# A gated scan, attention output and feed-forward kernel: the first step's bias as a TensorE product, fewer warm-up pairs, one mix moved

## The diff under test

The bias of step 0 no longer goes through GpSimd. The row of bout is loaded into partition 0 of a tile that was set to zero, and a product with a matrix of ones puts it into the attention bank, where the attention products of step 0 then add to it. A second such product spreads the row over 128 partitions into a free part of Wg's bank, and ScalarE copies it out for the other steps' bias. Three warm-up pairs stand in front of the first logits in place of five, one in place of two ahead of attn(0, 0), one in place of two behind attn(0, 1), and none ahead of k_prod(0, 0). wg_rows comes between the two halves of the first logits. On VectorE, mix(0, 0, 0), k's first, comes directly behind mix(0, 1, 0), r's first, ahead of both dots of step 3.

```diff
+        bias_row = sb("bias_row", [P, 2, C])
+        ones = sb("ones", [P, P])
...
@@ gpsimd
             def bias_rows():
-                pool.wait_ge(s_bout, 16)
+                pool.wait_ge(s_bias, 1)
                 gp.tensor_copy(bias_tiles[:, :, :], bias[:, :, :].to_broadcast([P, TILES, C])).then_inc(s_bias_tiles, 1)
-
-            def bias_first(p):
-                pool.wait_ge(s_bout, 16)
-                pool.wait_ge(s_x[0], 16)
-                tile = x_tok[0][:, tiles(p), :]
-                gp.tensor_tensor(tile, tile, bias[:, :, :].to_broadcast([P, 2, C]), ALU.add).then_inc(s_bias_first, 1)
...
-            bias_rows(); gated(0, 1); bias_first(0); bias_first(1); add_bias(1); small1(0, 0); gated(1, 0)
+            gated(0, 1); bias_rows(); add_bias(1); small1(0, 0); gated(1, 0); gated(1, 1); small1(0, 1)
...
@@ scalar
+            def bias_copy():
+                act.wait_ge(s_bias_spread, 1)
+                sc.activation(bias[:, 0, :], wg_bank[:, C:2 * C], ACT.Copy).then_inc(s_bias, 1)
...
-            act.dma_start(bias[:, 0, :], bout.rearrange("(a n) -> a n", a=1).to_broadcast([P, C])).then_inc(s_bout, 16)
+            act.wait_ge(s_row_zero, 1)
+            act.dma_start(bias_row[0:1, :, :], bout.rearrange("(a b n) -> a b n", a=1, b=1).to_broadcast([1, 2, C])).then_inc(s_bout, 16)
...
-            gate_all(0, 0); decay(0, 0); gate_all(0, 1); decay(0, 1); gate_all(1); weight_high(0); decay(1)
+            gate_all(0, 0); decay(0, 0); gate_all(0, 1); bias_copy(); decay(0, 1); gate_all(1); weight_high(0)
...
@@ vector
             def dot(s, p):
                 dve.wait_ge(s_wg, 1)
+                if s == len(WIDE_LOGITS):
+
+                    dve.wait_ge(s_bias, 1)
...
             def res1(s, p):
                 dve.wait_ge(s_attn, upto(s, p + 1))
                 if s == FIRST:
-                    dve.wait_ge(s_bias_first, p + 1)
+                    dve.wait_ge(s_x[0], 16)
...
+            v.memset(bias_row[:, :, :], 0.0).then_inc(s_row_zero, 1)
+            v.memset(ones[:, :], 1.0).then_inc(s_ones, 1)
...
-            stats1(0, 1); scan(1, 0); scan(1, 1); mix(0, 1, 0); dot(3, 0); mix(0, 0, 0); dot(3, 1); res1(1, 0)
+            stats1(0, 1); scan(1, 0); scan(1, 1); mix(0, 1, 0); mix(0, 0, 0); dot(3, 0); dot(3, 1); res1(1, 0)
...
@@ tensor
+            def bias_spread():
+                pe.wait_ge(s_ones, 1)
+                pe.wait_ge(s_bout, 16)
+                t.matmul(wg_bank[:, C:2 * C], ones[:, :], bias_row[:, 0, :], start=True, stop=True).then_inc(s_bias_spread, 1)
+
+            def bias_first(p):
+
+                pe.wait_ge(s_ones, 1)
+                pe.wait_ge(s_bout, 16)
+                if p == 1:
+                    pe.wait_ge(s_res1, 1)
+                t.matmul(attn_bank[:, :], ones[:, :], flat(bias_row), start=True, stop=False)
...
-                                            start=(n == 0 and h == 0), stop=(n == len(parts) - 1 and h == HALVES - 1))
+                                            start=(s != FIRST and n == 0 and h == 0),
+                                            stop=((s != FIRST or k % 2 == 1) and n == len(parts) - 1 and h == HALVES - 1))
...
-            keep_warm(); keep_warm(); keep_warm(); keep_warm(); keep_warm(); logits(0, 0); logits(0, 1)
-            keep_warm(); keep_warm(); attn(0, 0); logits(1); wg_rows(); attn(0, 1); keep_warm(); keep_warm()
+            keep_warm(); keep_warm(); keep_warm(); logits(0, 0); wg_rows(); logits(0, 1); bias_spread()
+            bias_first(0); keep_warm(); attn(0, 0); logits(1); bias_first(1); attn(0, 1); keep_warm()
             transpose_y(0, 0); keep_warm(); keep_warm(); keep_warm(); spread(2); attn(1, 0); transpose_y(0, 1)
-            keep_warm(); k_prod(0, 0); attn(1, 1); spread(3); r_prod(0, 0); v_prod(0, 0); attn(2, 0)
+            k_prod(0, 0); attn(1, 1); spread(3); r_prod(0, 0); v_prod(0, 0); attn(2, 0); k_prod(0, 1)
...
```

More of the change, by code:

```diff
@@ L129, in build @@
         s_bias_tiles = sem("s_bias_tiles")
-        s_bias_first = sem("s_bias_first")
+        s_ones = sem("s_ones")
+        s_row_zero = sem("s_row_zero")
+        s_bias_spread = sem("s_bias_spread")
+        s_bias = sem("s_bias")
         s_high = [sem(f"s_high{n}") for n in range(3)]
@@ L354, in _ @@
             pool.wait_ge(s_const, 2)
-            bias_rows(); gated(0, 1); bias_first(0); bias_first(1); add_bias(1); small1(0, 0); gated(1, 0)
[L356 to L365, removed]
+            gated(0, 1); bias_rows(); add_bias(1); small1(0, 0); gated(1, 0); gated(1, 1); small1(0, 1)
+            weight_low(0); add_bias(2); gated(2, 0); gated(2, 1); hid_low(2, 0); hid_low(2, 1); small1(1)
+            gated(3, 0); gated(3, 1); weight_low(1); add_bias(3); add_bias(4); hid_low(3, 0); hid_low(3, 1)
+            res2(0, 0); small1(2); gated(4, 0); gated(4, 1); add_bias(5); res2(0, 1); weight_low(2)
+            hid_low(4, 0); hid_low(4, 1); small1(3); gated(5, 0); add_bias(6); gated(5, 1); res2(1, 0)
+            res2(1, 1); hid_low(5, 0); hid_low(5, 1); small2(0); gated(6, 0); small1(4); res2(2, 0); add_bias(7)
+            gated(6, 1); res2(2, 1); small2(1); hid_low(6, 0); hid_low(6, 1); r_low(4, 0); small1(5)
+            r_low(4, 1); res2(3, 0); gated(7, 0); gated(7, 1); res2(3, 1); small2(2); hid_low(7, 0); r_low(5, 0)
+            small1(6); r_low(5, 1); res2(4, 0); small2(3); res2(4, 1); hid_low(7, 1); small1(7, 0); r_low(6, 0)
+            r_low(6, 1); small1(7, 1); small2(4); res2(5, 0); res2(5, 1); res2(6, 0); small2(5); res2(6, 1)
+            small2(6); small2(7, 0); small2_tile(2); small2_tile(3)
         @block.scalar
@@ L501, in _ @@
[L501 to L520, removed]
@@ L521, in _ @@
-            norm2(5, 0); relu(7, 1); square(7, 1); norm2(5, 1); sig_r(7, 1); norm2(6, 0); norm2(6, 1)
-            norm2(7, 0); norm2(7, 1)
+            gate_all(0, 0); decay(0, 0); gate_all(0, 1); bias_copy(); decay(0, 1); gate_all(1); weight_high(0)
+            decay(1); norm1(0, 0); norm1(0, 1); gate_cols(2); shift(0, 0); norm1(0, 2); gate_all(2); norm1(0, 3)
+            decay(2); gate_cols(3); shift(0, 1); hid_high(2, 0); relu(0, 0); hid_high(2, 1); square(0, 0)
+            weight_high(1); gate_all(3); decay(3); sig_r(0, 0); weight_high(2); norm1(1, 0); norm1(1, 1)
@@ new lines, in _ @@
+            relu(0, 1); shift(1, 0); hid_high(3, 0); sig_r(0, 1); gate_cols(4); square(0, 1); hid_high(3, 1)
+            shift(1, 1); carry(2); mixed_high(1, 0); gate_all(4); mixed_high(1, 1); decay(4); norm1(2, 0)
+            sig_r(1, 0); norm1(2, 1); gate_cols(5); relu(1, 0); hid_high(4, 0); relu(1, 1); sig_r(1, 1)
+            square(1, 0); square(1, 1); hid_high(4, 1); shift(2, 0); gate_all(5); shift(2, 1); mixed_high(2, 0)
+            decay(5); norm1(3, 0); mixed_high(2, 1); norm1(3, 1); sig_r(2, 0); gate_cols(6); hid_high(5, 0)
@@ new lines, in _ @@
+            carry(3); hid_high(5, 1); shift(3, 0); relu(2, 0); relu(2, 1); gate_all(6); square(2, 0)
+            sig_r(2, 1); square(2, 1); mixed_high(3, 0); shift(3, 1); norm2(0, 0); decay(6); mixed_high(3, 1)
+            gate_cols(7); norm1(4, 0); norm1(4, 1); sig_r(3, 0); carry(4); hid_high(6, 0); norm2(0, 1)
+            shift(4, 0); relu(3, 0); hid_high(6, 1); sig_r(3, 1); relu(3, 1); square(3, 0); square(3, 1)
+            shift(4, 1); gate_all(7); carry(5); mixed_high(4, 0); decay(7); norm1(5, 0); norm1(5, 1)
@@ new lines, in _ @@
+            mixed_high(4, 1); norm2(1, 0); sig_r(4, 0); norm2(1, 1); shift(5, 0); relu(4, 0); hid_high(7, 0)
+            relu(4, 1); sig_r(4, 1); square(4, 0); square(4, 1); shift(5, 1); mixed_high(5, 0); norm2(2, 0)
+            norm2(2, 1); norm1(6, 0); carry(6); mixed_high(5, 1); norm1(6, 1); carry(7); hid_high(7, 1)
+            sig_r(5, 0); sig_r(5, 1); shift(6, 0); shift(6, 1); relu(5, 0); relu(5, 1); square(5, 0)
+            square(5, 1); mixed_high(6, 0); norm2(3, 0); mixed_high(6, 1); norm2(3, 1); norm1(7, 0); sig_r(6, 0)
@@ L524, in _ @@
+            norm1(7, 2); shift(7, 0); sig_r(6, 1); relu(6, 0); relu(6, 1); mixed_high(7, 0); square(6, 0)
+            square(6, 1); shift(7, 1); norm2(4, 0); relu(7, 0); mixed_high(7, 1); norm2(4, 1); square(7, 0)
+            sig_r(7, 0); norm2(5, 0); relu(7, 1); square(7, 1); norm2(5, 1); sig_r(7, 1); norm2(6, 0)
+            norm2(6, 1); norm2(7, 0); norm2(7, 1)
         @block.vector
@@ L864, in _ @@
             pe.wait_ge(s_ident, 1)
-            keep_warm(); keep_warm(); keep_warm(); keep_warm(); keep_warm(); logits(0, 0); logits(0, 1)
-            keep_warm(); keep_warm(); attn(0, 0); logits(1); wg_rows(); attn(0, 1); keep_warm(); keep_warm()
+            keep_warm(); keep_warm(); keep_warm(); logits(0, 0); wg_rows(); logits(0, 1); bias_spread()
+            bias_first(0); keep_warm(); attn(0, 0); logits(1); bias_first(1); attn(0, 1); keep_warm()
             transpose_y(0, 0); keep_warm(); keep_warm(); keep_warm(); spread(2); attn(1, 0); transpose_y(0, 1)
```

(7 more changed lines are left out.)

## The computation

```python
g = sigmoid(x @ Wg[0] + bg[0])                       # one gate for each token
h[t] = (1 - g[t]) * h[t-1] + g[t] * x[t]             # scan over time
x = layernorm(x + h @ Wout.T + bout)
x_prev = x shifted by one token
xr = mu_r * x + (1 - mu_r) * x_prev
xk = mu_k * x + (1 - mu_k) * x_prev
r = sigmoid(xr @ W_r.T)
k_act = square(relu(xk @ W_k.T))
x = layernorm(x + r * (k_act @ W_v.T))
```

## Baseline

| what | value |
|---|---|
| time, median of 3 runs (lowest to highest) | 137.18 us (137.07 to 137.74) |
| the profiled execution, its own time | 136.94 us |
| its span in the profile | 134.9 us |
| busy share of the span: PE, DVE, ACT, POOL | 92%, 81%, 77%, 76% |
| share of the chain of waits: PE, POOL, DMA, DVE | 81%, 6%, 4%, 3% |
| mean granted TensorE clock | 0.987 of full speed |
| rate of the DMA engines from 6 to 9 us | 357 GB/s |

### One profiled run, no edit

One profiled execution on the slowest core, in us unless ns is written; L12 is line 12 of the kernel. 1 busy time (PEld: TensorE's weight loads), 2 busy tenths in 40 slices (PEclk: granted clock), 3 DMA queues, 4 the chain that ended last, 5 costly groups with the idle time before them and its releaser, 6 DMA issues.

```text
span 134.9 us, 2438 instructions
## 1 busy us (share of the span) xinstructions
PE 123.7 (92%) x722; PEld 110.0 (82%) x722; DVE 109.5 (81%) x210; ACT 103.6 (77%) x208; POOL 102.1 (76%) x143
## 2 busy tenths in 40 slices
PE   5959969999999999999999999999989899999920
PEld 5856859889999899889988999898988798989810
DVE  0087797999989997999998989899969966594791
ACT  3040765996887988999997999799977979995680
POOL 2068999479998998969898988987879720877561
PEclk9999999999999999999999999999999999999995
DMA  3899999995699270440009200030400040004237
GB/s 102 210 361 363 359 274 360 312 312 192 168 208 213 63 136 0 78 83 0 0 2 207 104 0 2 31 129 0 155 0 0 5 155 0 0 0 165 85 133 249
DMA packets 13325, 17.59 MB, mean 130 GB/s; under 512 B 768, under 2 KB 10624, under 8 KB 13312
## 3 DMA queue, kind: packets, MB, share of 16 engines
q1 hardware_dynamic: 12016, 13.63, 29.9%
q0 software_dynamic: 1008, 3.67, 14.7%
q10 hardware_dynamic: 288, 0.13, 0.6%
HBM read 9.57 MB, written 4.19 MB: 102 GB/s over the span
## 4 chain that ended last, share of the span: by engine, by line
PE 81%; POOL 6%; DMA 4%; DVE 3%; issue 2%; ACT 1%; POOLq 0%; SPq 0%; DVEq 0%
PE v_bank L847 20%; PE y_bank L836 19%; PE attn_bank L764 15%; PE k_bank L793 8%; DMA x_chan<-xT 4%; PE k_bank L816 4%; PE y_bank L782 4%; PE k_bank L803 3%; PE k_bank L811 2%; PE gate_bank L746 2%; POOL gx L292 2%; POOL x_tok L270 2%; DVE hidden L575 1%; PE y_bank L779 1%; PE k_bank L732 1%
## 5 line engine op out<-in xcount | busy, mean ns | idle before, releaser
L847 PE MATMUL v_bank<-wv,k_act 128*128 128x256 f32 x120 | 28.5, 381 | 0.5 <-issue 0.5
L847 PEld LDWEIGHTS v_bank<-wv,k_act 128*128 128x128 f32 x120 | 22.0, 190 | 3.5 <-issue 0.9
L333 POOL TENSOR_TENSOR o_tok<-o_tok,y_tok 128x512 f32<-128x512 f32 x14 | 18.4, 1321 | 2.3 <-DVE o_tok L646 2.3
L836 PE MATMUL y_bank<-wr,mixed_r 128*128 128x256 f32 x80 | 18.9, 380 | 0.0
L292 POOL TENSOR_TENSOR gx<-x_chan,gate_wide 128x512 f32<-128x512 f32 x14 | 18.6, 1359 | 0.3 <-issue 0.3
L318 POOL TENSOR_TENSOR norm<-norm,minus_half 128x4 f32<-128x4 f32 (+1 forms) x18 | 16.8, 932 | 1.5
L446 ACT ACTIVATE shifted<-y_bank,one_minus_mu 128x512 f32<-128x512 f32 x24 | 15.0, 686 | 3.6 <-PE y_bank L782 3.6
L299 POOL TENSOR_TENSOR hidden_lo<-hidden,hidden_hi 128x512 fp32r<-128x512 f32 x12 | 15.8, 1331 | 2.0 <-ACT hidden_hi L411 1.9
L836 PEld LDWEIGHTS y_bank<-wr,mixed_r 128*128 128x128 f32 x80 | 14.8, 190 | 1.9
L489 ACT ACTIVATE o_tok<-o_tok,norm 128x256 f32<-128x256 f32 x28 | 15.0, 596 | 1.4 <-POOL norm L322 1.4
L575 DVE TENSOR_TENSOR_SCAN hidden<-gate_bank,hidden,gx 128x512 f32<-128x512 f32 x12 | 14.9, 1268 | 0.0
(11 more groups left out here) (105 smaller groups left out, 316.8 us busy)
## 6 DMA issues: line engine op xcount, KB each, us to landing
x_tok<-x SPq DMA_DIRECT2D x8, 512.0 KB, 8.8
x_chan<-xT SPq DMA_DIRECT2D x7, 512.0 KB, 9.5
x_tok<-bias_tiles POOLq DMA_DIRECT2D x7, 512.0 KB, 5.2
out<-o_tok SPq DMA_DIRECT2D x7, 512.0 KB, 3.0
x_chan<-xT SPq DMA_DIRECT2D x2, 256.0 KB, 4.5
wout<-WoutT SPq DMA_DIRECT2D x1, 256.0 KB, 6.1
wk<-WkT SPq DMA_DIRECT2D x1, 256.0 KB, 8.6
wr<-WrT SPq DMA_DIRECT2D x1, 256.0 KB, 9.0
```

The lines of the kernel that those rows point to most:

```text
L333: gp.tensor_tensor(pair(o_tok[s % ROW_BUFS], p), pair(o_tok[s % ROW_BUFS], p), pair(y_tok[s % ROW_BUFS], p), ALU.add).then_inc(s_res2, 1)
L836: last = t.matmul(y_bank[p][:, (k % 2) * C:(k % 2 + 1) * C], part[:, h, k * P:(k + 1) * P], w[:, h, :], start=(n == 0 and h == 0), stop=(n ...
L847: last = t.matmul(v_bank[:, (k % 2) * C:(k % 2 + 1) * C], k_act[s % 2][:, h, k * P:(k + 1) * P], wv[:, h, :], start=(h == 0), stop=(h == H ...
```

## Measured

Faster: a run takes 0.8% less time than it did.

The changed kernel took 136.12 us (median of 15 executions, 135.25 to 138.03) against 137.12 us for the kernel before: a ratio of 0.992, 95% interval 0.9897 to 0.9942, or 1.0 us. Run again later, the same kernel took 136.65 us (12 executions) against 137.06 (0.9973, 0.995 to 0.9996), or 0.4 us. All ratios leave out executions over 1.5% slower than the fastest of the same kernel as a slower state: two of these 15, and two and three of 12 where pair and mix, and the pair alone, were put back at the end.

The account below looks back on a forecast made before the run. From 20 us to 129 us the chain of waits was taken to be almost all TensorE. Gains of 0.45 us (warm-up pair) and 0.2 us (earlier loads) summed to 0.65 us, giving 136.5 us, range 135.9 to 137.2.

Parts of the forecast that it names:

- TensorE is back to back behind the scan, so the pair counts in full: Behind the second step's scan: removing the warm-up pair, with k's mix directly behind r's, wins the full 0.45 us.
- GpSimd's bias additions gain little: Before 20 us: little follows from GpSimd losing its bias additions; VectorE waits for the third step's load until 14.82.
- the loads come 0.2 us sooner, at most 0.36: Opening loads: dropping the 128 KB broadcast frees 0.36 us at 357 GB/s; 0.2 us of it was counted.
- the bias product ahead of the second attention product cancels against the earlier first logits: TensorE's front: the bias product pushes the second attention product from 14.13 by about 0.7 us; earlier first logits cancel this.
- The way to the other side: Front: with six warm-up products the clock could rise later, attention starts about 1 us later, 137.7 us; slower given 0.15.

## Afterwards

### Why the prediction was right in its time, and where its steps were off

The forecast was 136.5 us (135.9 to 137.2), a gain of 0.65 us made up of 0.45 for the warm-up pair ahead of k's first product and 0.2 for earlier loads. The measured 136.12 us lies inside the range; the gain was 1.0 us, and 0.4 when the same kernel was run again.

The main cause has two parts. One is the place behind the second step's scan: with only the pair taken out and k's mix moved in the kernel before, the time fell from 137.12 to 136.41 us (ratio 0.9949), the surest part of the gain. The other is the broadcast of the bias that is no longer loaded. Loaded again, unread, in the changed kernel, it left 136.66 us (0.9947), just what pair and mix give alone, so without the earlier loads the rest of the change is worth nothing measurable. This second part is shown by the loads and the spans (134.8 us on the mean with the broadcast, 134.1 without), not by the time alone, which lies between the two measurements of the changed kernel. Here "the opening" is all up to TensorE going on behind the second step's scan, and "the stretch" is from there to the first r product.

- **That TensorE is back to back behind the scan, so the pair counts in full.** This held: with only the pair put back in the changed kernel, the stretch grew from 6.68 to 7.13 us, 0.45. In the time this loss is not clear of the scatter: with pair and mix both put back the changed kernel took 135.74 us in four executions and 137.13 in twelve later ones. The term was too small, though. VectorE also reached the second step's residual 0.7 us sooner once k's mix stood ahead of the dots (22.95 for 23.66 us with the two edits alone), so the scan of step 2 no longer held TensorE, and the stretch fell by 0.67.
- **That GpSimd's bias additions gain little.** This held for GpSimd's time in the changed kernel: with two such additions done again, unread, it took 135.94 us (0.9915). They filled time in which GpSimd waits for step 1's x, and cost 0.15 us in the stretch. It is not so everywhere: with the row loaded but the additions and the five pairs in front kept, the second step's scan waited 0.43 us for GpSimd, behind those additions.
- **That the loads come 0.2 us sooner, at most 0.36.** This is the mis-sized term. It was worked out as bytes over the rate that the DMA engines reached later, 128 KB at 357 GB/s. The loads came sooner by far more. The second half of xT (the transposed x that the first logits read) landed 5.8 to 6.8 us after its issue in the three traces with the broadcast and 3.1 to 4.0 in the eight without. SyncE issued the third step's x at 5.53 to 5.75 us with it and at 4.53 to 5.48 without. Between the two profiled executions the half landed about 1.85 us sooner (5.2 for 7.06), the third step's dots began 0.99 sooner, and the opening ended 0.81 sooner. On the mean the opening gained less: the fall of the mean span less the 0.67 us of the stretch leaves an estimated 0.6 us in the first measurement and 0.2 in the second. In the kernel before, the half landed together with the broadcast (7.06 and 7.0 us), though it was issued on another engine's queue. The Trainium skill, "DMA: Bandwidth & Descriptors", section "Issuing engines are not separate DMA queues", says that transfers started by different engines end up on the same 16 DMA engines and interleave there; the trace agrees, as SyncE's load came about 1.85 us sooner without ScalarE's 128 KB. The packets' own time was also more than forecast: ScalarE's queue took 9.4% of the 16 engines' first 8 us before and 1.1% after, an estimated 0.66 us. Why the hold was longer still was not tried.
- **That the bias product ahead of the second attention product cancels against the earlier first logits.** It did not: the attention product started 0.67 us sooner (13.46 for 14.13). By the forecast's own load term the second half of the logits would still have waited for xT, which comes only 0.2 to 0.36 sooner; with the load at 5.2 us, TensorE's own order set the front. With five pairs in front, in the changed kernel, the trace has VectorE waiting 0.93 us for the attention product and the opening ending at 20.31 us; the time, 136.67 us, leaves open what this costs.
- **The way to the other side, a TensorE clock that rises later with fewer pairs.** It came about in part: the first logits took 1.72 us in the changed kernel and 1.03 before. But they start 1.28 us sooner (4.26 for 5.54), the second half ran at full speed (1.03 us), and attention was not later. The Trainium skill, "TensorE: Matmul & The Clock Gate", Part 1: The HAM clock gate, says that the place of the rise among the first products differs between executions of one kernel; the traces agree, with 1.72 and 1.39 us for the first logits in two executions of the changed kernel. The number of pairs does not decide it alone: over all kernels they took 1.10 to 1.92 us behind three pairs, and behind five 1.03 in three traces and 1.87 in one.
- **What the forecast did not have.** Of the 1.4 us that the span lost in the profiled executions, the time kept only 0.67: time less span went from 2.04 to 2.77 us. The next section but one has the counts. Why this is so was not tried and stays open.

That the time fell inside the range is therefore in part luck. Two terms were too small (0.67 for 0.45, and 0.81 for 0.2 in the profiled execution), and 0.73 us outside the span, of which the forecast knew nothing, took half of the sum back.

The warm-up pairs that went ahead of the first attention product and behind the second were not tried by themselves. TensorE still waits for VectorE's scans behind both places in the changed kernel, 0.28 and 1.47 us, so little can hang on them.

### What to carry to other kernels

Price a broadcast load by what it holds up, not by its bytes: look at which transfers land together with it, which are issued behind it, and what waits for those. When a load comes sooner, see which engine's order binds next, and shorten that too. Here, with the broadcast or the long warm-up or both GpSimd's additions and the long warm-up left in, the opening ended at 20.3 to 21.0 us (one trace each), in place of 18.7 to 20.1. Where single executions scatter by more than the effect, compare one stretch of the trace between two fixed events: that stretch gave 6.68 us in five traces while the times of the kernels overlapped. And take more than one trace: the profiled execution can be an early or a late one.

### What the runs showed of the hardware

- Without the broadcast, the opening varied from execution to execution: over traces of kernels that share the changed kernel's opening, with three pairs in front and only the row loaded, it ended at 18.68, 19.25, 19.32, 19.34, 19.49 and 20.09 us, following the landing of step 1's and step 2's x. With the broadcast in the kernel before it ended at 20.13 and 20.19.
- Time less span was 1.84 to 2.05 us in all of 58 executions of the kernel before, and 1.85 to 1.96 in 7 with only mix and pair changed. In the changed kernel it was 1.76 to 1.85 in 14 and 2.58 to 3.17 in 11 of the 25 executions that are compared, 4 of 13 in the first measurement (ratio 0.992) and 7 of 12 in the second (0.9973). On the mean that is 0.3 us between the two; the other 0.4 us is the span itself, 133.9 us on the mean in the first and 134.3 in the second. It goes with the broadcast that is not loaded: over all kernels, 30 of 72 compared executions without the broadcast had over 2.2 us, and none of 69 with it, though only four of these were of the changed kernel with the broadcast loaded again. What lengthens the time outside the span is not known.
- The column of the granted clock stood at 1.00 from 4 to 6 us in both traces, though the same two products took 1.72 us in one and 1.03 in the other. That TensorE ran at the lower of its two levels (1.2 and 2.4 GHz) for part of them is read from the durations there, not from that column.
